# Expert stage of a mixture of experts: Strassen's seven float32 products against three float32r products of split operands

**Profiler page.** One profiled execution on the slowest core, in us unless ns is written; L12 is line 12 of the kernel. 1 busy time (PEld: TensorE's weight loads), 2 busy tenths in 40 slices (PEclk: granted clock), 3 DMA queues, 4 the chain that ended last, 5 costly groups with the idle time before them and its releaser, 6 DMA issues. The chain is left out here.

```text
span 5472.1 us, 153160 instructions
## 1 busy us (share of the span) xinstructions
PE 5094.9 (93%) x47196; PEld 4195.5 (77%) x47196; DVE 4506.5 (82%) x11049; ACT 3788.4 (69%) x8339; POOL 2029.7 (37%) x1692
## 2 busy tenths in 40 slices
PE   1999999979999999799999999975999999999998
PEld 0777777758888888577777777743999998999997
DVE  7888888868888888599999999978777777777776
ACT  5899999958888888577777777745444444444443
POOL 1332232223333333244444444421444444444443
PEclk9999999989999999899999999987999999999999
DMA  6777777746776766477777777733233223223221
GB/s 190 184 188 188 188 188 189 185 128 195 198 196 195 198 197 190 122 188 185 185 187 181 187 184 185 186 92 46 40 59 58 37 56 59 34 51 58 43 42 24
DMA packets 631729, 750.97 MB, mean 137 GB/s; under 512 B 143365, under 2 KB 560334, under 8 KB 631472
## 3 DMA queue, kind: packets, MB, share of 16 engines
q1 hardware_dynamic: 575136, 679.62, 47.5%
q0 software_dynamic: 49152, 63.09, 7.3%
q10 hardware_dynamic: 7184, 5.00, 0.4%
HBM read 476.49 MB, written 272.24 MB: 137 GB/s over the span
## 5 line engine op out<-in xcount | busy, mean ns | idle before, releaser
L1925 POOL DMA_INDIRECT out_dram<-exp_gated,exp_token x256 | 426.6, 1666 | 887.8 <-DMA out_dram<-exp_gated,exp_token 324.3
L1011 DVE TENSOR_REDUCE F_tops<-F_score 128x2 f32<-128x512 f32 x1024 | 668.5, 685 | 21.1 <-PE F_score L706 12.8
L871 ACT ACTIVATE F_probs<-F_scoreT 128x512 f32<-128x512 f32 x1024 | 571.4, 591 | 75.2 <-PE F_scoreT L677 73.8
L1011 DVE TENSOR_REDUCE A_tops<-A_score 128x3 f32<-128x384 f32 x1024 | 526.8, 553 | 83.5 <-PE A_score L696 65.1
L871 ACT ACTIVATE A_probs<-A_scoreT 128x384 f32<-128x384 f32 x1024 | 463.2, 481 | 17.1 <-PE A_scoreT L665 8.7
L1011 DVE TENSOR_REDUCE X_tops<-X_score 128x4 f32<-128x484 f32 x512 | 325.7, 657 | 82.5 <-PE X_score L701 78.3
L677 PE MATMUL F_scoreT<-QS,KS 98*128 98x256 bf16 x2048 | 374.4, 274 | 4.9 <-ACT F_probs L871 4.0
L706 PE MATMUL F_score<-KS,QS 96*128 96x256 bf16 x2048 | 372.0, 273 | 6.2 <-DVE F_tops L1011 4.5
L1702 ACT ACTIVATE exp_hT<-exp_hT,exp_b 128x512 f32<-128x512 f32 x512 | 338.7, 711 | 3.1 <-DVE exp_hT L1857 3.1
L1906 POOL DMA_INDIRECT exp_x<-d_h,exp_token x256 | 279.0, 1090 | 159.0 <-DMA exp_w<-in_L_ffn_w_dram 81.4
L871 ACT ACTIVATE X_probs<-X_scoreT 121x512 f32<-121x512 f32 x512 | 289.0, 590 | 48.1 <-PE X_scoreT L673 38.6
(11 more groups left out here) (394 smaller groups left out, 15987.5 us busy)
## 6 DMA issues: line engine op xcount, KB each, us to landing
QS<-d_q SPq DMA_DIRECT2D x384, 192.0 KB, 3.7
KS<-d_k SPq DMA_DIRECT2D x256, 192.0 KB, 4.0
QS<-d_q SPq DMA_DIRECT2D x384, 128.0 KB, 3.9
KS<-d_k SPq DMA_DIRECT2D x256, 128.0 KB, 4.0
d_q<-A_q_parts SPq DMA_DIRECT2D x64, 384.0 KB, 3.0
d_k<-A_k_parts SPq DMA_DIRECT2D x64, 384.0 KB, 2.8
QS<-d_q SPq DMA_DIRECT2D x384, 64.0 KB, 3.6
d_q<-X_q_parts SPq DMA_DIRECT2D x64, 384.0 KB, 2.6
```

Of the source, the lines that this page charges most:

```text
L871: nc.scalar.activation(probs[m][0:KR, at:at + HB, :].rearrange("p u x -> p (u x)"), scoreT[i % TB][0:KR, 0:HB * TCOL], ACT.Exp)\
L1011: nc.vector.tensor_reduce(dst, src, AX.X, ALU.max).then_inc(score_read, 1)
L1925: nc.gpsimd.indirect_dma_start(out, bass.IndirectOffsetOnAxis(token[j % (2 * XB)][:, s:s + 1], 0), gated[par][:, s, :], None, bounds_check ...
```

**Starting point.**

- median of 3 runs: 5474.61 us (5471.27 to 5476.64)
- span of the profiled execution: 5472.1 us
- its mean granted TensorE clock: 0.979
- busy: TensorE, VectorE, ScalarE, GpSimd: 5094.9, 4506.5, 3788.4, 2029.7 us
- expert stage, 4000 to 4200 us: TensorE, VectorE, ScalarE, GpSimd: 200.00, 151.29, 88.92, 86.78 us

**Computes.**

```python
h = jax.nn.relu(jnp.einsum('ecd,edf->ecf', buf, w1) + b1[:, None, :])     # d = 256, f = 1024
y = (jnp.einsum('ecf,efd->ecd', h, w2) + b2[:, None, :]) * (1.0 - MOE_TOKEN_DROPOUT)
y1 = y[top1, jnp.minimum(s1, C - 1)]
y2 = y[top2, jnp.minimum(s2, C - 1)]
...
return g1[:, None] * y1 + g2[:, None] * y2
```

**Patch.** Every operand is held as two float32r tiles, a high one and a rest (the value less its high one). Each product is replaced by three: high by high, high by rest, rest by high. Strassen's sums, and the buffers and waits for them, are gone. Layer 1 is 8 hidden tiles of 6 products of 512 columns, layer 2 is 8 x 4 x 3 products of 256 columns, both accumulating in PSUM. ScalarE evicts each hidden tile twice (whole, and high in float32r), and VectorE subtracts. The weights are split once an expert, from one buffer that the next expert's load reuses. The transposes of a chunk stand together between the layers.

```diff
+    XB, HB, OB = 4, 4, 2
     with ExitStack() as ctx:
         sb, ps, sem = allocators(nc, ctx, "exp_")
-        w1 = [sb(f"w1{i}", [P, 2, 1024]) for i in range(2)]
-        w2 = [sb(f"w2{i}", [P, NF, 256]) for i in range(2)]
+        w1_in, w2_in, b2_in = sb("w1_in", [P, 2, 1024]), sb("w2_in", [P, NF, 256]), sb("b2_in", [P, 256])
+        w1_hi, w1_lo = ([sb(f"w1_{s}{i}", [P, 2, 1024], F32R) for i in range(2)] for s in ("hi", "lo"))
+        w2_hi, w2_lo = ([sb(f"w2_{s}{i}", [P, NF, 256], F32R) for i in range(2)] for s in ("hi", "lo"))
...
-        xT = [sb(f"xT{i}", [P, 2, NS]) for i in range(2)]
-        hT = [sb(f"hT{i}", [P, NF, NS]) for i in range(2)]
+        xT_hi, xT_lo = (sb(f"xT_{s}", [P, 2, NS], F32R) for s in ("hi", "lo"))
+        whole = [sb(f"whole{i}", [P, NS]) for i in range(OB)]
+        hT_hi, hT_lo = (sb(f"hT_{s}", [P, NF, NS], F32R) for s in ("hi", "lo"))
...
+        turn = [ps(f"turn{i}", [P, NS]) for i in range(2)]
+        hid = [ps(f"hid{i}", [P, NS]) for i in range(HB)]
+        res = [ps(f"res{i}", [P, 2, 256]) for i in range(2)]
...
+        def quarter(k, s):
+
+            if s < 2:
+                return [t[:, s, :] for t in (w1_in, w1_hi[k], w1_lo[k])]
+            half = slice((s - 2) * NF // 2, (s - 1) * NF // 2)
+            return [t[:, half, :] for t in (w2_in, w2_hi[k], w2_lo[k])]
...
+                    for k in range(2):
+                        e = 2 * r + k
+                        if not last_expert(r, k):
+                            sp.wait_ge(w_split, 4 * e + 4)
+                            sp.wait_ge(biases, 2 * e + 2)
+                            weights(e + 1)
...
-                            mm(s[:, 0, :], ws(0, u), xs(0), start=True, stop=False, skip_group_check=True)
-                            mm(s[:, 1, :], ws(2, u), xs(2), start=False, stop=False, skip_group_check=True)
...
+                        for f in range(NF):
+                            need(pe, h_hi, NF * n + f - HB + 1)
+                            h, fs = hid[f % HB], slice(f * P, (f + 1) * P)
+                            for a in range(2):
+                                mm(h[:, :], w1_hi[k][:, a, fs], xT_hi[:, a, :], start=a == 0, stop=False)
+                                mm(h[:, :], w1_hi[k][:, a, fs], xT_lo[:, a, :], start=False, stop=False)
+                                last = mm(h[:, :], w1_lo[k][:, a, fs], xT_hi[:, a, :], start=False, stop=a == 1)
+                            last.then_inc(hid_full, 1)
...
+                        for f in range(NF):
+                            pe.wait_ge(h_split, NF * n + f + 1)
+                            for t in range(4):
+                                o, ts = res[t // 2][:, t % 2, :], slice(t * P, (t + 1) * P)
+                                mm(o, hT_hi[:, f, ts], w2_hi[k][:, f, :], start=f == 0 and t % 2 == 0, stop=False,
+                                   skip_group_check=True)
+                                mm(o, hT_hi[:, f, ts], w2_lo[k][:, f, :], start=False, stop=False, skip_group_check=True)
+                                last = mm(o, hT_lo[:, f, ts], w2_hi[k][:, f, :], start=False, stop=f == NF - 1,
+                                          skip_group_check=True)
+                                if f == NF - 1 and t == 1:
+                                    last.then_inc(res_full, 1)
+                            if f < NF - 1:
+                                last.then_inc(h_used, 1)
+                            else:
+                                last.then_inc(res_full, 1)
...
+                def copy_half(n, a):
+                    act.wait_ge(turned, 2 * n + a + 1)
+                    if a == 0:
+                        need(act, hid_full, NF * n)
+                    nc.scalar.activation(xT_hi[:, a, :], turn[a][:, :], ACT.Copy).then_inc(x_hi, 1)
...
+                        for f in range(NF):
+                            act.wait_ge(hid_full, NF * n + f + 1)
+                            need(act, h_split, NF * n + f - OB + 1)
+                            nc.scalar.activation(whole[f % OB][:, :], hid[f % HB][:, :], ACT.Relu, bias=b1[k][:, f:f + 1])\
+                                .then_inc(h_whole, 1)
+                            if f < NF - 1:
+                                need(act, h_used, (NF - 1) * (n - 1) + f + 1)
+                            else:
+                                need(act, res_full, 2 * n)
+                            nc.scalar.activation(hT_hi[:, f, :], hid[f % HB][:, :], ACT.Relu, bias=b1[k][:, f:f + 1])\
+                                .then_inc(h_hi, 1)
+                        if another(n):
+                            copy_half(n + 1, 0)
+                            copy_half(n + 1, 1)
+                        for t in range(2):
+                            act.wait_ge(res_read, 2 * n + t + 1)
...
+                def split_rows(n, a):
+                    dve.wait_ge(x_hi, 2 * n + a + 1)
+                    v.tensor_tensor(xT_lo[:, a, :], turn[a][:, :], xT_hi[:, a, :], ALU.subtract).then_inc(x_split, 1)
+
+                def split_rest(e, k, s):
+                    raw, high, low = quarter(k, s)
+                    dve.wait_ge(w_hi, 4 * e + s + 1)
+                    v.tensor_tensor(low, raw, high, ALU.subtract).then_inc(w_split, 1)
...
+                        for f in range(NF):
+                            dve.wait_ge(h_whole, NF * n + f + 1)
+                            dve.wait_ge(h_hi, NF * n + f + 1)
+                            v.tensor_tensor(hT_lo[:, f, :], whole[f % OB][:, :], hT_hi[:, f, :], ALU.subtract).then_inc(h_split, 1)
+                        if another(n):
+                            split_rows(n + 1, 0)
+                            split_rows(n + 1, 1)
+                        if not last_expert(r, k):
+                            if c == 2:
+                                dve.wait_ge(w_in, 48 * (e + 2))
+                            if 2 <= c < 6:
+                                raw, high, _ = quarter(1 - k, c - 2)
+                                v.tensor_copy(high, raw).then_inc(w_hi, 1)
+                                split_rest(e + 1, 1 - k, c - 2)
...
-                        if another(n):
-                            mix_rows(n + 1, 1 - par)
-                        dve.wait_ge(res_pair, n + 1)
-                        v.tensor_tensor(third_r[:, :], side_r[:, 1, :], pair_r[:, :], ALU.add).then_inc(res_joined, 1)
-                        v.tensor_tensor(both_r[:, :], side_r[:, 0, :], pair_r[:, :], ALU.add).then_inc(res_joined, 1)
-                        dve.wait_ge(res_joined, 2 * n + 1)
-                        v.tensor_tensor(corners[3], by_tile(side_r[:, 0, :]), by_tile(third_r[:, :]), ALU.add).then_inc(res_read, 1)
-                        dve.wait_ge(res_closed, n + 1)
-                        dve.wait_ge(res_joined, 2 * n + 2)
-                        v.tensor_tensor(corners[1], by_tile(last_r[:, 0, :]), by_tile(both_r[:, :]), ALU.add)
-                        v.tensor_tensor(corners[2], by_tile(last_r[:, 1, :]), by_tile(third_r[:, :]), ALU.add).then_inc(res_read, 1)
...
+                        for t in range(2):
+                            dve.wait_ge(res_full, 2 * n + t + 1)
+                            rows_t = y[par][:, 2 * t:2 * t + 2, :].rearrange("p s n -> p (s n)")
+                            v.scalar_tensor_tensor(rows_t, res[t][:, :, :].rearrange("p s n -> p (s n)"), 0.8,
+                                                   b2s[k][:, :, :].rearrange("p s n -> p (s n)"), ALU.mult, ALU.add)\
+                                .then_inc(res_read, 1)
...
```

More of the change, by code:

```diff
@@ L3 @@
 from contextlib import ExitStack
-F32, BF16, U8, I32 = mybir.dt.float32, mybir.dt.bfloat16, mybir.dt.uint8, mybir.dt.int32
+F32, BF16, U8, I32, F32R = mybir.dt.float32, mybir.dt.bfloat16, mybir.dt.uint8, mybir.dt.int32, mybir.dt.float32r
 ALU = mybir.AluOpType
@@ L1510, in experts @@
         first, gate = [[sb(f"{n}{i}", [P, 4, 1]) for i in range(2)] for n in ("first", "gate")]
[L1511 to L1523, removed]
+        turn = [ps(f"turn{i}", [P, NS]) for i in range(2)]
+        hid = [ps(f"hid{i}", [P, NS]) for i in range(HB)]
+        res = [ps(f"res{i}", [P, 2, 256]) for i in range(2)]
         x_in = [sem(f"x_in{i}") for i in range(XB)]
-        (turned, xT_ready, mixed, folded, led, led_kept, cornered, corner_read, sided, pair_kept, joined, side_read, closed, summed, hid_read, raised, res_led, res_kept, res_corner, res_full,
-         res_pair, res_joined, res_closed, res_read, scaled, folded2,
+        (w_in, w_hi, w_split, turned, x_hi, x_split, hid_full, h_whole, h_hi, h_split, h_used, res_full, res_read,
          biases, gated_ready, added, chosen, cleared, listed) = (sem(n) for n in (
[L1528 to L1531, removed]
+            "w_in", "w_hi", "w_split", "turned", "x_hi", "x_split", "hid_full", "h_whole", "h_hi", "h_split", "h_used",
+            "res_full", "res_read", "biases", "gated_ready", "added", "chosen", "cleared", "listed"))
```

(192 more changed lines are left out.)

46 lines of the change are left out of this document (removed).

**Effect.** The kernel now needs 3.4% less time.

The kernel after takes 5288.27 us (median of 4 runs, 5285.71 to 5298.91) against 5474.05 us before: 185.8 us less, ratio 0.9663 with a 95% interval of 0.965 to 0.9677. The profiled execution is the longest of the four, with a span of 5297.2 us.

A forecast was written before the change was run, and what follows sets the result against it. TensorE was taken to bound the expert stage's 64 chunks: 25.3 us a chunk falling to 22.1, 3.2 us less, saves 205 us, with some us added ahead of the loop, giving 5275 us, range 5245 to 5340.

The forecast's parts named there:

- The cost of a column: Expert-stage products on TensorE: a float32r column likeliest costs what a bfloat16 column does, 0.107 to 0.115 us by the forecast's range.
- the chunk after: Expert stage: a chunk of the changed kernel lasts 22.1 us with transposes and a small gap, 3.2 us less than before.
- the transposes: Expert stage on TensorE: the eight transposes of a chunk take 1.2 us.
- the 192 product steps: Both layers of a chunk on TensorE after the change: the 192 steps take 20.6 to 22.1 us.
- The chunk before: Expert stage of the kernel before: a chunk has 176 records and lasts 25.3 us, 24.1 of it products.
- some loss at the start: Ahead of the expert loop: the first expert's split adds some us.
- No other engine ended last: Expert stage, per chunk: ScalarE 12.8 us, VectorE some 12 subtractions at 0.68 us, GpSimd 18.6 us, under TensorE's 22.1.
- GpSimd as a cap: Expert-stage scatters and gathers: rounds of 4.7 us, 18.6 us a chunk, cap any gain at some 6.7 us a chunk.
- The strongest rival: Expert-stage products: two passes a float32r column, chunk 42.5 us, kernel 6570 us; chance of slower by over 0.2% was 0.11.

**Why the prediction was right, and which term was mis-sized.**

**The main cause.** The change is faster because a column in float32r costs about a quarter of one in float32: by the traces 256 columns take TensorE 0.43 us in float32 (two records of 0.216), 0.114 in float32r and 0.109 in bfloat16. With what bfloat16 takes counted as one pass, a float32 product has four and a float32r product one. The stage is bound by TensorE's columns before and after: 14336 float32 columns a chunk (57344 passes) became 49152 float32r columns. By the traces a chunk went from 25.47 to 22.76 us, and 64 times 2.71 us is 173 of the 185.8 us. With one plain float32 product in place of the three, all else as in the kernel after, the kernel took 5645.25 us, 173 us more than the kernel before: dropping Strassen's sums and their waits brought nothing. With the third product of layer 2 left out most chunks fell by 3.63 us, 0.113 us for each of 32 products, and the kernel took 5083.18 us, 205 us less than the kernel after, which shows that the columns set the end.

**The cost of a column was taken from bfloat16, and that held roughly.** The prediction put 256 float32r columns at 0.107 to 0.115 us, from bfloat16 steps of an attention stage; they take 0.114 us, and products of 512 columns 0.229. The Trainium skill, page "FP8 and Floating Point Precision", section "TensorE Precision Notes", says that true float32 takes four passes and that a reduced mode truncates float32 operands. An estimate from that page, if float32r is such a mode and takes one pass, is a quarter of the cost for a column; the traces agree nearly, with 0.43 against 0.114 us for 256 columns (0.27).

**The mis-sized term: the chunk after.** The prediction took 22.1 us a chunk; it is 22.76 us. The missing 0.66 us x 64 is 42 us of gain. With the 1.2 us that the prediction gave the transposes, 22.1 us leave at most 20.9 for the 192 product steps, in the lower part of its range of 20.6 to 22.1; they take 21.97. The runs show why: with the same products in bfloat16 they take 20.84, as the sum had it, and float32r costs 1.1 us a chunk on top. The transposes take 0.79 us and not 1.2, which gives back 0.4. This was partly made up for. The chunk before was 25.47 us and not 25.3 (11 us over 64); its split was off too, as the products of 128 columns step by 0.223 us and not by half of 0.43, so that all products take 24.6 us and the transposes 0.87, where the prediction had 24.1 and 1.2. And the first chunk, the pause in the middle, the stage's start and the tail gave some 10 us that were not in the sum, where some loss at the start had been expected. 205 - 42 + 11 + 10 = 184 us, against 185.8 measured. That the forecast came within 13 us owes something to luck, as these errors cancel in part.

**No other engine ended last.** That held. ScalarE was put at 12.8 us a chunk and has 12.6; its first-layer evictions are 0.68 us long by their records but start 0.59 us apart within a pair, so a pair fits in the 1.37 us that TensorE now needs for a hidden tile. VectorE's subtractions take 0.69 us and were put at 0.68.

**GpSimd as a cap.** The prediction said that four rounds of scatter and gather, 18.6 us a chunk, cap any gain at 6.7 us. With one product of three left out in both layers TensorE's columns need some 15.4 us at full clock, and the chunk stays at 19.5 us on average, with TensorE waiting for gathered rows and GpSimd for its own scatters; that kernel took 5077.56 us, as much as with the product left out in layer 2 alone (5083.18) within the spread of executions. In both, the chain that ended last runs through the scatters' landings for 18% of the span and through TensorE for 2%; in the kernel after TensorE has 28%. The mechanism is shown; the floor is 0.9 us higher than stated, as the usual round is 4.76 us instead of 4.65 and a few take 6 to 10.

**The strongest rival,** a float32r column in two passes with a chunk of 42.5 us, did not happen: the chunk is 22.76 us.

**What to carry to other kernels.**

Where TensorE is busy all the time in float32, count passes times columns for each way of writing the product before counting products: here seven float32 products of four passes lost against three float32r products of one pass for each full product, 57344 against 49152. The passes do not all cost the same (0.429 ns a column and pass in the mix of narrow and wide float32 products, 0.447 in float32r), so the products of a chunk gained 2.6 us where the count alone gives 3.5. Price the new type from its own measured step where possible, as the small surcharge of float32r over bfloat16 cost 68 us here. Look for the next bound before the first one is lowered: the chain of scatters stood at 18.6 us in the trace before, and it leaves only some 3 us a chunk to any further saving on TensorE.

**What the runs showed of the hardware.**

- A float32r product of 512 columns steps by 0.229 us and one of 256 by 0.114, in proportion to its columns. In bfloat16 the steps are 0.216 and 0.109 us, at the same granted clock of 1.00. The columns of plain float32 take 0.420 ns a pass over both layers (27.55 us for 65536 passes), about as bfloat16's do and less than the 0.447 ns of float32r.
- The weight load's record is 189 ns for float32r and 98 ns for bfloat16. The Trainium skill, page "TensorE: Matmul & The Clock Gate", section "Weight-path perf modes — Fast Weight Load (FWL) and DoubleRow", says that a fast load is on for 128 weights of a type other than float32. The two records agree with it if float32r counts as float32. Float32r costs 0.63 us a chunk over bfloat16 in layer 1 with its 48 loads and 0.50 us in layer 2 with its 96, which speaks against the load as what makes float32r slower here; no run changed the load alone.
- float32r streams fell into a slower pace of 0.119 instead of 0.114 us for 256 columns, in the kernel after in every fourth chunk. In a second trace of it the pace ended at a 2 to 3 us pause of TensorE and did not come back. With products left out it came in other chunks, 6 of 64 with layer 2 cut and 27 of 64 with both; in bfloat16 and plain float32 it came in none. What sets it is open.
- Transposes of float32 tiles took 0.79 us for eight among float32r products and 0.87 us among bfloat16 or float32 ones.
- Four scatters and gathers a chunk, 18.6 us by a round of 4.65 us in the trace before, took 19.5 us when they were the bound, with one product of three left out in both layers.
